# The product of the probabilities with the context as three fp32r terms, with the low part made on VectorE

## The chip, the cores and the metric

The kernel runs on one core of one Trainium2 chip. The metric is device time in microseconds (us), the median of several executions. A profile of one execution of the kernel stands behind every row below.

## What is computed

The program is four layers on x (4 batches, 256 rows, 256 columns) with a context of 4 x 256 x 128: a state space layer, a quantised feed-forward layer, a cross attention with 16 heads of 128, and a mixture of 8 experts. The change lies in the attention. Cut to that:

```python
q = (hidden_states @ Wq).reshape(B, Sq, H, D)
k = (encoder_hidden_states @ Wk).reshape(B, Skv, H, D)
v = (encoder_hidden_states @ Wv).reshape(B, Skv, H, D)
q = rmsnorm(q, gq)
k = rmsnorm(k, gk)
scores = jnp.einsum('bqhd,bkhd->bhqk', q, k) * scale
attn = jax.nn.softmax(scores, axis=-1)
out = jnp.einsum('bhqk,bkhd->bqhd', attn, v)
out = out.reshape(B, Sq, H * D)
return out @ Wo
```

The kernel folds Wv and Wo of each head into one matrix G (128 x 256) beforehand. So a head multiplies its probabilities with the raw context first (256 x 256 by 256 x 128, called U here), and U with G after that.

## The kernel before

The attention runs over 64 heads, numbered n = 0 to 63, 16 for each of 4 batches. A head passes through these steps, each named as in the code:

- `piece` (PE, by the helper `three`): a 128 x 512 stretch of the projections for four heads, as three fp32r products (high by high, high by low, low by high) that go through `L330`. There are 64 pieces, two of keys (3 matmuls) and two of queries (6 matmuls) for each group of four heads. ScalarE copies them out (`L782`), GpSimd squares them (`L1329`), VectorE sums (`L1111`, `L1114`), GpSimd takes the power (`L1340`) and scales (`L1344`).
- `piece_T`: four transposes (`L517`), copied out by VectorE (`L1127` or `L1129`).
- `scores`: two fp32 matmuls (`L527`); VectorE finds the row maxima (`head_max`, `L1135`, `L1140`), ScalarE takes the exponentials (`softmax`, `L789`, two of 128x256), VectorE the reciprocal of the sums (`head_recip`, `L1145`), GpSimd scales (`normalise`, `L1349`).
- `probs_T`: four transposes (`L537`) into bank 2 or 3 of PSUM; ScalarE copies all 128x512 of it out in one instruction (`PT_half`, `L797`).
- `values`: two fp32 matmuls of 128x256 (`L550`) give U in bank 4; VectorE copies it out (`U_out`, `L1151`).
- `project_out`: two fp32 matmuls with G (`L559`).

Every engine takes its instructions strictly in the order in which they are written. That order comes from `plan()`, which gives each step of each head a due time in heads, and from the table `AFTER`, which adds an offset for each engine; `in_order` sorts by the sum. On VectorE a head's turn runs `values` (copy of U), `head_max`, `piece_T`, `piece` sums, `scores` (reciprocal). Between these stand the steps of the other layers: for batches 1 to 3 the feed-forward layer of the next batch runs between the heads of the batch before (`f_up` on ScalarE is two Gelus of 128x512 and one of 128x1024, `L747` and `L752`, and a table load on each side; `f_round` on VectorE is `L1079` and `L1080`), and the routing of the experts (`m_...`). The experts' own products follow the last head; their `down` step (`L640`) also has fp32r matmuls of 128x256.

PE's `project_out(n)` waits for the copy of U(n), and `values(n)` for the copy of U(n-1), since U has one bank.

## Time and profile before

| what | value |
|---|---|
| time, median of 3 runs | 754.33 us (752.97 to 755.04) |
| span of the profiled execution | 750.3 us |
| PE busy with matmuls | 623.2 us (83%) |
| VectorE busy | 561.1 us (75%) |
| GpSimd busy | 385.4 us (51%) |
| ScalarE busy | 322.2 us (43%) |
| attention, first row maximum to last copy of U | 281.7 to 607.5 us |

The profiled execution's own time is not listed apart from its span. The median of the runs is 4.0 us above the span, which is what lies around it. Busy shares are means over stages with different limits, so a change in the attention is to be read from the rows of that stage. A matmul row's duration includes the way through the array, and rows overlap; the spacing of two rows is what a matmul costs its engine.

### The profile page before, as it was taken

The numbers are of one execution on the slowest core, as the hardware profiler recorded it, in microseconds if no ns is written. First come the engines' busy times: TensorE is split into PE (matmuls) and PEld (weight loads), VectorE is DVE, ScalarE is ACT, GpSimd is POOL, SyncE is SP. The second block draws the span as 40 slices with busy tenths as digits, with TensorE's granted clock in tenths as the row PEclk, the third lists the DMA queues.
The fourth block names the chain that finished last, engine by engine and source line by source line (L and its number), as shares of the span: only waits on it lengthen the run. The fifth ranks groups of instructions, "written<-read, shape, count | busy, mean of one in ns | idle before, by whom it ended". The sixth has DMA issues, their size and how long they took to land.

```text
span 750.3 us, 9077 instructions
## 1 busy us (share of the span) xinstructions
PE 623.2 (83%) x2889; PEld 455.3 (61%) x2896; DVE 561.1 (75%) x1013; ACT 322.2 (43%) x625; POOL 385.4 (51%) x326
## 2 busy tenths in 40 slices
PE   5827676666664676999999989999999989999996
PEld 4313232332222454887777867878888867777785
DVE  4899999989969767778689877996678565444432
ACT  3643232322223427444763558535544553333331
POOL 1534444445551267777775876668777312222232
PEclk9968988889986979999999999999999999999998
DMA  8300000400001000000000000020000020211001
GB/s 298 127 1 0 0 0 0 169 0 0 0 1 56 0 1 0 1 1 1 1 1 1 1 1 1 1 86 0 1 1 1 1 83 0 65 43 43 1 0 57
DMA packets 8063, 19.66 MB, mean 26 GB/s; under 512 B 1417, under 2 KB 4881, under 8 KB 7249
## 3 DMA queue, kind: packets, MB, share of 16 engines
q1 hardware_dynamic: 7936, 18.73, 7.2%
q8 instruction: 24, 0.39, 0.2%
q0 software_dynamic: 80, 0.36, 0.2%
q14 instruction: 23, 0.18, 0.1%
HBM read 18.04 MB, written 1.05 MB: 25 GB/s over the span
## 4 chain that ended last, share of the span: by engine, by line
PE 43%; DVE 32%; issue 12%; POOL 6%; ACT 5%; DMA 1%; SPq 0%; POOLq 0%; DVEq 0%; ACTq 0%
PE ps L330 15%; DVE work L983 8%; PE ps L640 5%; PE ps L527 5%; PE ps L550 5%; POOL work L1294 4%; PE ps L559 4%; DVE hs L1135 3%; DVE rr L1111 2%; ACT work L723 2%; PE ps L537 2%; PE ps L517 2%; PE ps L626 1%; DMA x<-in_x 1%; DVE st L869 1%
## 5 line engine op out<-in xcount | busy, mean ns | idle before, releaser
L1294 POOL TENSOR_TENSOR work<-work,bcz 128x1024 f32<-128x1024 f32 x31 | 80.2, 2586 | 95.1 <-DVE work L983 95.1
L789 ACT ACTIVATE work<-ps,hs,rq 128x256 f32<-128x256 f32 x128 | 71.2, 560 | 101.5 <-DVE hs L1140 99.2
L983 DVE TENSOR_TENSOR_SCAN work<-work 128x1024 f32<-128x1024 f32 x32 | 98.7, 3087 | 0.0
L388 PE MATMUL ps<-work,nwin 128*128 128x512 f32 x128 | 76.0, 726 | 16.1 <-POOL work L1294 10.6
L1360 POOL TENSOR_TENSOR rK<-work,rK 128x512 fp32r<-128x512 f32 (+1 forms) x28 | 36.1, 1288 | 96.2 <-ACT rK L837 96.2
L723 ACT ACTIVATE work<-ps,nacol 128x1020 f32<-128x1020 f32 x32 | 35.6, 1111 | 110.7 <-DVE work L983 104.0
L330 PE MATMUL ps<-rA 128*128 128x512 f32 (+1 forms) x304 | 78.9, 393 | 1.1 <-DVE x L1156 1.1
L1329 POOL TENSOR_TENSOR work<-work 128x512 f32<-128x512 f32 x64 | 66.8, 1044 | 22.3 <-ACT work L782 21.8
L1135 DVE TENSOR_REDUCE hs<-ps 128x2 f32<-128x512 f32 x64 | 44.0, 688 | 39.3 <-PE ps L527 38.8
L1349 POOL TENSOR_TENSOR work<-work,hs 128x512 f32<-128x512 f32 x64 | 66.6, 1041 | 11.8 <-DVE hs L1145 11.8
L401 PE MATMUL ps<-rA,sel 128*128 128x512 f32 x64 | 28.7, 534 | 52.1 <-ACT work L723 39.0
L559 PE MATMUL ps<-G,work 128*128 128x256 f32 x256 | 67.1, 385 | 2.1 <-DVE work L1151 1.6
L527 PE MATMUL ps<-stage 128*128 128x256 f32 x256 | 66.5, 383 | 0.0
L550 PE MATMUL ps<-work,ctxn 128*128 128x256 f32 x256 | 66.4, 382 | 0.0
L782 ACT COPY work<-ps 128x512 f32<-128x512 f32 x64 | 37.7, 588 | 59.7 <-PE ps L330 59.6
L330 PEld LDWEIGHTS ps<-rA 128*128 128x128 f32 (+1 forms) x304 | 54.5, 186 | 12.4 <-issue 1.7
L330 PE MATMUL ps<-rA,xT 128*128 128x512 f32 x192 | 57.2, 435 | 4.2 <-ACT bcz L747 1.7
L401 PEld LDWEIGHTS ps<-rA,sel 128*128 128x128 f32 x64 | 11.6, 219 | 79.4 <-ACT work L723 54.3
L1245 DVE TENSOR_TENSOR work<-ps,work 128x512 f32<-128x512 f32 (+1 forms) x28 | 19.4, 691 | 52.1 <-PE ps L330 52.1
L388 PEld LDWEIGHTS ps<-work,nwin 128*128 128x128 f32 x128 | 26.6, 223 | 50.0 <-POOL work L1294 28.1
L527 PEld LDWEIGHTS ps<-stage 128*128 128x128 f32 x256 | 48.5, 191 | 8.5
L550 PEld LDWEIGHTS ps<-work,ctxn 128*128 128x128 f32 x256 | 47.6, 190 | 6.1
(216 smaller groups left out, 1359.4 us busy)
## 6 DMA issues: line engine op xcount, KB each, us to landing
bcz<-in_moe SPq DMA_DIRECT2D x14, 384.0 KB, 3.1
stage<-in_w SPq DMA_DIRECT2D x2, 1024.0 KB, 9.8
G<-in_Wo SPq DMA_DIRECT2D x1, 2048.0 KB, 9.9
stage<-in_Wq SPq DMA_DIRECT2D x1, 2048.0 KB, 7.5
x<-in_x SPq DMA_DIRECT2D x1, 1024.0 KB, 8.3
cstage<-in_Wk SPq DMA_DIRECT2D x1, 1024.0 KB, 10.9
stage<-in_WvT SPq DMA_DIRECT2D x1, 1024.0 KB, 4.7
out<-work SPq DMA_DIRECT2D x4, 256.0 KB, 2.2
```

What stands on the lines that cost most here:

```text
L330: last = pe.matmul(out, a, r, start=(n == 0), stop=(n == len(terms) - 1))
L388: last = pe.matmul(ps[:, 6 + hf, :], nwin[:, P - CH - CH * jj:2 * P - CH - CH * jj], hC[t % 3][:, 512 * hf:512 * hf + 512], start=(jj == 0 ...
L527: last = pe.matmul(ps[:, n % 2, qt * S:qt * S + S], qT[:, G_ % RING, a, qt * P:qt * P + P], kT[:, G_ % RING, a, :], start=True, stop=True)
L550: last = pe.matmul(ps[:, 4, 0:S], ctxn[:, 2 * b + kt, :], PT[n % 3][:, kt, :], start=(kt == 0), stop=(kt == 1))
L559: last = pe.matmul(ps[:, 5, qt * DM:qt * DM + DM], Us[n % 3][:, qt * P:qt * P + P], G[:, h, :], start=(h == 0 and qt == 0), stop=(h == H - ...
L723: act.activation(dA[t % 2].rearrange("p (b l) -> p b l", b=B)[:, :, 1:S], ps[:, 0:2, :].rearrange("p a (b l) -> p (a b) l", b=2)[:, :, 1:S ...
L789: act.activation(Pb[n % 4][:, qt, :], ps[:, n % 2, qt * S:qt * S + S], ACT.Exp, bias=hs[:, n % 4, 2 + qt:3 + qt], scale=rq[:, (n // GRP) % ...
L983: dve.tensor_tensor_scan(hb[t % 2], dA[t % 2], dBu[t % 2], 0.0, ALU.mult, ALU.add).then_inc(s["scan_done"], 1)
L1135: dve.tensor_reduce(hs[:, n % 4, 0:2], ps[:, n % 2, :].rearrange("p (a k) -> p a k", a=2), AX.X, ALU.max).then_inc(s["hmax"], 1)
L1294: pool.tensor_tensor(hC[t % 3], hb[t % 2], Cs, ALU.mult).then_inc(s["hc_done"], 1)
L1329: pool.tensor_tensor(psq[p % 2], praw[p % 4], praw[p % 4], ALU.mult).then_inc(s["psq_done"], 1)
L1349: pool.tensor_tensor(Pb[n % 4], Pb[n % 4], hs[:, n % 4, 6:8].unsqueeze(2).to_broadcast([P, 2, S]), ALU.mult).then_inc(s["pnorm_done"], 1)
```

## The change

The probabilities go to the product as a high and a low part, and so does the context. `values` becomes the helper `three` on 128x256 tiles: six fp32r matmuls a head in place of two fp32 ones. ScalarE's copy out of PSUM (`PT_half`) now rounds to fp32r and gives the high part; a new VectorE step, `PT_low`, subtracts it from the same PSUM bank and gives the low part. `values(n)` waits for both, and `probs_T(n)` waits for `PT_low(n-2)` where it waited for the copy. The context is split once, the high part by ScalarE (into `sel`, which is free after the state space layer), the low part by VectorE inside `w_low(0)`. In `AFTER`, ScalarE's `m_route` moves from -0.17 to 0.1, and VectorE gets `probs_T` at 0.7. The buffer that software-made DMA descriptors use is set to 2048 bytes to make room.

```diff
 AFTER = {
-    "act": {..., "a_lnT": 0.35, "m_route": -0.17,
+    "act": {..., "a_lnT": 0.35, "m_route": 0.1,
...
-    "dve": {"piece": 0.65, "head_max": 0.2, "scores": 0.715, "piece_T": 0.13, ...
+    "dve": {"piece": 0.65, "head_max": 0.2, "scores": 0.715, "probs_T": 0.7, "piece_T": 0.13, ...
...
+        PTr = sb("PTr", [P, 5, 512], F32R)
+        ctxnL = sb("ctxnL", [P, NT, DC], F32R)
...
-        PT = [work[:, 5120 + 512 * i:5632 + 512 * i].rearrange("p (k q) -> p k q", k=2) for i in range(3)]
+        PTH = [PTr[:, i, :].rearrange("p (k q) -> p k q", k=2) for i in range(3)]
+        PTL = [PTr[:, 3 + i, :].rearrange("p (k q) -> p k q", k=2) for i in range(2)]
+        ctxnH = sel
...
             def probs_T(n):
                 pe.wait_ge(s["pnorm_done"], n + 1)
                 if n >= 2:
-                    pe.wait_ge(s["PT_evac"], n - 1)
+                    pe.wait_ge(s["PT_low"], n - 1)
...
-                pe.wait_ge(s["PT_evac"], n + 1)
+                pe.wait_ge(s["PT_high"], n + 1)
+                pe.wait_ge(s["PT_low"], n + 1)
                 if n >= 1:
                     pe.wait_ge(s["U_evac"], n)
-                for kt in range(2):
-                    last = pe.matmul(ps[:, 4, 0:S], ctxn[:, 2 * b + kt, :], PT[n % 3][:, kt, :], start=(kt == 0), stop=(kt == 1))
-                last.then_inc(s["U_done"], 1)
+                three(pe, ps[:, 4, 0:S], [(ctxnH[:, 2 * b + kt, :], ctxnL[:, 2 * b + kt, :], PTH[n % 3][:, kt, :], PTL[n % 2][:, kt, :])
+                                          for kt in range(2)]).then_inc(s["U_done"], 1)
...
             def f_stat(b):
                 if b == 0:
+                    act.wait_ge(s["ld_ctxn"], 48)
+                    act.wait_ge(s["ubc_done"], ST)
+                    act.copy(ctxnH[:, :, :], ctxn[:, :, :]).then_inc(s["cn_split"], 1)
                     act.wait_ge(s["ld_wq"], 16)
-                    act.wait_ge(s["ubc_done"], ST)
...
-                act.copy(PT[n % 3].rearrange("p k q -> p (k q)"), ps[:, 2 + n % 2, :]).then_inc(s["PT_evac"], 1)
+                act.copy(PTH[n % 3].rearrange("p k q -> p (k q)"), ps[:, 2 + n % 2, :]).then_inc(s["PT_high"], 1)
...
+                    dve.wait_ge(s["cn_split"], 1)
+                    dve.tensor_tensor(ctxnL[:, :, :], ctxn[:, :, :], ctxnH[:, :, :].bitcast(F32), ALU.subtract).then_inc(s["cn_split"], 1)
...
+            def PT_low(n):
+                dve.wait_ge(s["PT_high"], n + 1)
+                if n >= 2:
+                    dve.wait_ge(s["U_done"], n - 1)
+                dve.tensor_tensor(PTL[n % 2].rearrange("p k q -> p (k q)"), ps[:, 2 + n % 2, :],
+                                  PTH[n % 3].rearrange("p k q -> p (k q)").bitcast(F32), ALU.subtract).then_inc(s["PT_low"], 1)
...
-    nc = bacc.Bacc("TRN2", target_bir_lowering=False, num_devices=1)
+    nc = bacc.Bacc("TRN2", target_bir_lowering=False, num_devices=1, dynamic_dma_scratch_size=2048)
```

How this stands in the order of the engines is shown at three places. The first is VectorE around `f_round(4)`, at about 377 us of the trace of before. Before, from the row sum of a piece on:

```order
L1114 TENSOR_SCALAR rr<-rr 128x4
L1027 RECIPROCAL q<-q 128x1
L1028 SCALAR_TENSOR_TENSOR q<-q 128x1
L1074 TENSOR_TENSOR q<-q,k 128x1
L1145 RECIPROCAL hs<-hs 128x2
L1079 TENSOR_SCALAR bcz<-bcz,q 128x1024
L1080 TENSOR_SCALAR bcz<-bcz 128x1024
L1151 COPY work<-ps 128x256
L1135 TENSOR_REDUCE hs<-ps 128x2
```

VectorE at the same place, after the change (the lines of the changed kernel are 6 to 15 higher: L1153 is the reciprocal, L1159 `PT_low`, L1166 the copy of U, L1143 the maximum):

```order
L1122 TENSOR_SCALAR rr<-rr 128x4
L1033 RECIPROCAL q<-q 128x1
L1034 SCALAR_TENSOR_TENSOR q<-q 128x1
L1082 TENSOR_TENSOR q<-q,k 128x1
L1153 RECIPROCAL hs<-hs 128x2
L1159 TENSOR_TENSOR PTr<-ps,PTr 128x512
L1087 TENSOR_SCALAR bcz<-bcz,q 128x1024
L1088 TENSOR_SCALAR bcz<-bcz 128x1024
L1166 COPY work<-ps 128x256
L1143 TENSOR_REDUCE hs<-ps 128x2
```

`PT_low(16)` stands right behind the reciprocal, ahead of `f_round` and of the copy of U(15). For every head up to 61 the step stands behind the reciprocal of head n+2 (in three of them with the short copy of `m_cwT` between the two).

The second place is ScalarE around the first `m_route`, at about 395 us. Before (L789 is the exponentials, L802 `m_route`, L797 the copy of the transposed probabilities, L782 that of a piece):

```order
L789 ACTIVATE work,hs<-ps,hs,rq 128x256 x2
L802 ACTIVATE work<-ps,work 128x8 x2
L797 COPY work<-ps 128x512
L782 COPY work<-ps 128x512
L789 ACTIVATE work,hs<-ps,hs,rq 128x256 x2
```

ScalarE after the change (L795 is the exponentials, L803 the high part, L808 `m_route`, L788 the copy of a piece):

```order
L795 ACTIVATE work,hs<-ps,hs,rq 128x256 x2
L803 CAST PTr<-ps 128x512
L808 ACTIVATE work<-ps,work 128x8 x2
L788 COPY work<-ps 128x512
L795 ACTIVATE work,hs<-ps,hs,rq 128x256 x2
```

The high part now stands ahead of the routing's exponentials and no longer behind them.

The third place is PE in the last heads, where no pieces are left. Before (L537 transposes the probabilities, L559 `project_out`, L550 `values`):

```order
L537 MATMUL ps<-ident,work 128x128 x4
L559 MATMUL ps<-G,work 128x256 x2
L550 MATMUL ps<-work,ctxn 128x256 x2
L559 MATMUL ps<-G,work 128x256 x2
L550 MATMUL ps<-work,ctxn 128x256 x2
```

PE after the change (L541 the transposes, L563 `project_out`, L334 the helper `three`, L531 the scores):

```order
L541 MATMUL ps<-ident,work 128x128 x4
L563 MATMUL ps<-G,work 128x256 x2
L334 MATMUL ps<-PTr,sel 128x256 x2
L334 MATMUL ps<-PTr,ctxnL 128x256
L334 MATMUL ps<-PTr,sel 128x256 x2
L334 MATMUL ps<-PTr,ctxnL 128x256
L531 MATMUL ps<-stage 128x256 x2
```

Six matmuls stand where two stood; the order of the steps on PE is the same.

## Rows read from the trace of the kernel before

**Rows 1.** The page: busy time of the engines, and the ending chain by engine.
```profile
PE 623.2 (83%) x2889; PEld 455.3 (61%) x2896; DVE 561.1 (75%) x1013; ACT 322.2 (43%) x625; POOL 385.4 (51%) x326
...
PE 43%; DVE 32%; issue 12%; POOL 6%; ACT 5%; DMA 1%; SPq 0%; POOLq 0%; DVEq 0%; ACTq 0%
```

**Rows 2.** Windows: start:end, length; busy PE, PEld, DVE, ACT, POOL; granted clock.
```profile
280.00:300.00 20.00, 13.30 (x64) 9.79 (x64) 15.48 (x34) 15.92 (x31) 14.65 (x15) 0.91 0.00 0
...
386.00:472.00 86.00, 81.92 (x455) 67.38 (x456) 71.89 (x199) 48.69 (x115) 62.33 (x64) 1.00 0.00 1
```

**Rows 3.** Chain in order of time: start, length, what; fp32, then fp32r spacings.
```profile
526.09 0.86 PE ps L550 x4
...
644.06 1.62 PE ps L640 x12
645.68 2.75 PE ps L330 x12
```

**Rows 4.** One line's instructions: durations in ns, minimum/median/maximum; the split of xT.
```profile
L775 ACT CAST xT<-ps x4: 586/600/602, 260.5 to 508.3; 128x512 fp32r<-128x512 f32 x4
...
L1103 DVE TENSOR_TENSOR xT<-ps,xT x4: 691/692/693, 261.1 to 508.9; 128x512 fp32r<-128x512 f32 x4
```

**Rows 5.** Timeline at the context's split: start, length, engine, instruction.
```profile
239.50 2.36 DVE L1055 TENSOR_TENSOR rA<-stage,rA 128x1024 fp32r<-128x1024 f32 x2
```

**Rows 6.** Timeline of one steady head; [idle before <-releaser].
```profile
522.25 0.58 ACT L797 COPY work<-ps 128x512 f32<-128x512 f32 x1
...
522.83 0.42 DVE L1151 COPY work<-ps 128x256 f32<-128x256 f32 x1 [0.18 <-PE ps L550]
...
524.39 0.69 DVE L1135 TENSOR_REDUCE hs<-ps 128x2 f32<-128x512 f32 x1 [1.13 <-PE ps L527]
```

**Rows 7.** Chain at two reciprocals (L1145), each followed by another VectorE instruction.
```profile
432.56 0.07 DVE hs L1145
432.64 0.22 DVE work L1151
...
439.79 0.06 DVE hs L1145
```

**Rows 8.** Timeline at heads 0, 14 and 16, beside the Gelu steps.
```profile
297.28 0.69 DVE L1135 TENSOR_REDUCE hs<-ps 128x2 f32<-128x512 f32 x1 [2.81 <-PE ps L527]
...
369.07 0.58 ACT L797 COPY work<-ps 128x512 f32<-128x512 f32 x1
369.20 0.17 DVE L1145 RECIPROCAL hs<-hs 128x2 f32<-128x2 f32 x1 [1.00 <-ACT work L789]
...
377.42 0.17 DVE L1145 RECIPROCAL hs<-hs 128x2 f32<-128x2 f32 x1
...
377.50 0.73 DVE L1079 TENSOR_SCALAR bcz<-bcz,q 128x1024 f32<-128x1024 f32 x1
...
378.27 0.69 DVE L1080 TENSOR_SCALAR bcz<-bcz 128x1024 bf16<-128x1024 f32 x1
...
378.88 0.42 DVE L1151 COPY work<-ps 128x256 f32<-128x256 f32 x1
...
380.31 0.57 ACT L797 COPY work<-ps 128x512 f32<-128x512 f32 x1
...
381.32 1.03 PE L559 MATMUL ps<-G,work 128*128 128x256 f32 x4
```

**Rows 9.** Timeline of one of the last heads.
```profile
591.24 0.69 DVE L1135 TENSOR_REDUCE hs<-ps 128x2 f32<-128x512 f32 x1 [0.37 <-PE ps L527]
...
593.26 0.58 ACT L797 COPY work<-ps 128x512 f32<-128x512 f32 x1
...
593.48 0.42 DVE L1151 COPY work<-ps 128x256 f32<-128x256 f32 x1
...
594.27 0.69 DVE L1135 TENSOR_REDUCE hs<-ps 128x2 f32<-128x512 f32 x1 [0.37 <-PE ps L527]
```

**Rows 10.** The page, DMA issues: what, queue, count, size, us to landing.
```profile
xT<-in_esel POOLq DMA_DIRECT2D x1, 352.0 KB, 4.0
```

More of the change, by code:

```diff
@@ L118 @@
 AFTER = {
-    "act": {"piece": 0.13, "scores": 0.4, "probs_T": 0.5, "f_up": 0.22, "f_stat": -0.28, "G": 0.69, "a_lnT": 0.35, "m_route": -0.17,
+    "act": {"piece": 0.13, "scores": 0.4, "probs_T": 0.5, "f_up": 0.22, "f_stat": -0.28, "G": 0.69, "a_lnT": 0.35, "m_route": 0.1,
             "x_split": 0.06, "w_split": 0.25, "gate": 0.55, "cw": 0.4},
-    "dve": {"piece": 0.65, "head_max": 0.2, "scores": 0.715, "piece_T": 0.13, "values": 0.39, "project_out": 0.08, "f_xqT": 0.1,
+    "dve": {"piece": 0.65, "head_max": 0.2, "scores": 0.715, "probs_T": 0.7, "piece_T": 0.13, "values": 0.39, "project_out": 0.08, "f_xqT": 0.1,
             "f_hT": 0.16, "f_down": 0.32, "a_lnT": 0, "m_T": 0.23, "m_route": 0.38, "m_cwT": -0.15, "x_split": 0.6, "w_split": 0.03,
@@ L272, in build @@
                      "fst fpow fnorm fxl fscale fq fqT_done fqT_evac mm1_done g1_done fact fpow2 fhq fT_done fT_evac mm2_done "
-                     "x2_done prs prv_done G_done G_evac wk_split wqh wql "
+                     "x2_done cn_split prs prv_done G_done G_evac wk_split wqh wql "
                      "aln apow axn axT_done axTH axTL piece_done raw_done psq_done pnorm pT_done pT_evac "
-                     "sc_done hmax exps hrec pnorm_done PT_done PT_evac U_done U_evac y_done x3_done "
+                     "sc_done hmax exps hrec pnorm_done PT_done PT_high PT_low U_done U_evac y_done x3_done "
                      "mln mpow mxn mxT_done mxT_evac cwz rl_done rneg rexp cw_ready cwT_done cwT_evac cwc xmh xml wsplit wsplitL "
@@ L544, in values @@
                     pe.wait_ge(s["G_evac"], H // 2)
-                    pe.wait_ge(s["ld_ctxn"], 48)
-                pe.wait_ge(s["PT_evac"], n + 1)
+                    pe.wait_ge(s["cn_split"], 2)
+                pe.wait_ge(s["PT_high"], n + 1)
+                pe.wait_ge(s["PT_low"], n + 1)
                 if n >= 1:
                     pe.wait_ge(s["U_evac"], n)
-                for kt in range(2):
-                    last = pe.matmul(ps[:, 4, 0:S], ctxn[:, 2 * b + kt, :], PT[n % 3][:, kt, :], start=(kt == 0), stop=(kt == 1))
-                last.then_inc(s["U_done"], 1)
+                three(pe, ps[:, 4, 0:S], [(ctxnH[:, 2 * b + kt, :], ctxnL[:, 2 * b + kt, :], PTH[n % 3][:, kt, :], PTL[n % 2][:, kt, :])
+                                          for kt in range(2)]).then_inc(s["U_done"], 1)
             def project_out(n):
@@ L633, in down @@
                     pe.wait_ge(s["exps"], 2 * 16 * B)
-                    pe.wait_ge(s["PT_evac"], 16 * B)
+                    pe.wait_ge(s["PT_low"], 16 * B)
                 for tt in range(4):
@@ L1254, in weighted @@
                     dve.tensor_tensor(hm_, ps[0:rows, 6, :], hm_, ALU.mult).then_inc(s["m2_done"], 1)
-            mine = dict(x1=x1, piece=piece_stats, head_max=head_max, scores=head_recip, piece_T=piece_evac, values=U_out,
+            mine = dict(x1=x1, piece=piece_stats, head_max=head_max, scores=head_recip, probs_T=PT_low, piece_T=piece_evac, values=U_out,
                         project_out=y_ready, f_stat=f_stat, f_norm=f_norm, w_low=w_low, f_quant=f_quant, f_xqT=f_xqT, f_peak=f_peak,
```

## The prediction, made before the changed kernel was run

> **What bounds the kernel now.** I read the page first: PE has 83% of the span and 43% of the chain that ended last, VectorE 75% and 32% of the chain [rows 1]. So neither engine alone sets the end, and the question is which of the two it is at each place where something is added or taken. The windows come next. In 16 heads of the middle (386 to 472 us) PE shows 81.9 us of 86.0 and VectorE 71.9, at a granted clock of 1.00, which is the 2.4 GHz level [rows 2]. VectorE has 14.1 us free there, 0.88 us a head. Last come the chain in order of time and the timeline, to see where that free time lies. In a plain head it lies in one piece ahead of the row maximum: 1.13 us of waiting for the scores [rows 6]. Where the feed-forward layer and the routing run between the heads, there is none: the chain goes through VectorE from one instruction to the next [rows 7].
>
> **What the change does to PE.** A head's values cost 4 rows in 0.86 us now, 0.216 us each, two rows to an fp32 matmul [rows 3]. Six fp32r matmuls take their place. The nearest price for 128x256 in fp32r is the experts' down step: 12 in 1.62 us, 0.135 us each [rows 3], so 0.81 us a head. The gain is 0.055 us a head. It counts only in heads whose chain is on PE, which I read as 42 of 64, so 2.3 us. The other bound comes from the wider fp32r matmuls, 12 of 128x512 in 2.75 us or 0.229 us each [rows 3]: half of that for half the columns is 0.115 us, so 0.69 us a head and a gain of 0.17 us, 7.3 us in 42 heads. Half of an fp32 row's 0.216 us would be 0.108 us, 0.65 us a head and a gain of 0.22 us, 9.1 us in all. I take 0.135, because that row has this very shape and weights that also change at each matmul.
>
> The Trainium skill, FP8 and Floating Point Precision, section TensorE Precision Notes, says that true FP32 takes four passes of the array. An estimate from that page, three passes in place of four, would make the head 0.65 us and the gain 9 us. The trace's down step disagrees with so plain a rule, since its 0.135 us is 62% of 0.216 us and not half of it.
>
> **What it does to ScalarE.** The copy of 128x512 becomes a rounding one: 0.60 us by L775 against 0.58 us now [rows 4, 6]. ScalarE has 37 us free in those 86 [rows 2], so I cost the 0.02 us at nothing. The context's high part is one more copy ahead of the idle time after the state space layer, also nothing. The move of `m_route` behind the copy matters only in that the new VectorE step doesn't wait for it. The smaller descriptor buffer touches the one transfer that GpSimd issues, 352 KB that land in 4.0 us [rows 10] ahead of the experts' part; nothing.
>
> **What it does to VectorE.** `PT_low` is a subtraction of 128x512 with one operand in PSUM and an fp32r result. L1103 is the same instruction: 0.69 us [rows 4]. There are 64, so 44 us of work go onto an engine that has 0.88 us a head free. I go through the places by what ends the wait there.
>
> (a) The split of the context adds one subtraction of 128x1024 inside a run of VectorE work without a gap; L1055 does the same in 2.36/2, so 1.2 us [rows 5], fully on the path.
>
> (b) Plain heads. The new step can start when the high part is there: 522.25 + 0.58 + 0.07 = 522.90. It ends at 523.59, the copy of U at 524.02, and the next row maximum starts at 524.39 [rows 6]. The 1.13 us of waiting hide it, with 0.37 us left. Cost nothing; if that cover is gone, 0.7 us a head.
>
> (c) Heads at which the chain of before passes on VectorE across the place of the new step. At the reciprocals at 432.56 and 439.79 us the chain goes straight on in VectorE [rows 7]. I find 16 such heads: n = 3, 10, 11, 17, 18, 20, 21, 26, 27, 33, 34, 36, 37, 49, 52 and 53. Each gets 0.69 us and a hand-over, 0.70: 11.2 us. This is a lower bound in kind, as the path of before is still there and gets longer.
>
> (d) The Gelu steps. On ScalarE the two Gelus of `f_up` stand between the exponentials and the copy. VectorE's reciprocal of head 18 is at 377.42, but the copy of head 16 ends only at 380.31 + 0.57 = 380.88 [rows 8]. Before, nobody on VectorE waited for it. Now `PT_low(16)` does, and behind it are queued `f_round` (0.73 and 0.69 us), the copy of U(15) and all later maxima; PE's `project_out(15)` waits for that copy. It is 380.88 + 0.07 + 0.69 + 1.42 + 0.42 = 383.5 us, and `project_out(15)` started at 381.32 [rows 8]: 2.2 us late. Two heads earlier, `PT_low(14)` waits for the copy that ends at 369.65, 0.35 us behind the reciprocal, and takes 0.69 us itself; with the 0.1 us that remains of head 13's wait this shifts the exponentials and so the Gelus by about 1.2 us. Together 3.4 us. The pattern comes again in the next batch (n = 29 to 32), so 6.8 us. At n = 0 the same wait, some 3.4 us and then 0.69 and 1.42 us of work, is partly hidden by 2.81 us of idle time ahead of the maximum at 297.28 [rows 8]; about 1.3 us come through. The bounds are nothing (PE takes other work in between) and 2 x 4.5 us.
>
> (e) The last heads have no pieces, and a head takes 594.27 - 591.24 = 3.03 us. Now a loop closes in VectorE's order: the maximum at 591.24, the copy on ScalarE until 593.84, then 0.07 + 0.69 for the low part, 0.42 for the copy of U, and the next maximum not before 595.05 [rows 9]. That is 3.81 us in place of 3.03, three times: 2.3 us. The two heads before, with a longer turn, get less, and a slack between the copy of U and its user takes some of it back: 2.5 us in all.
>
> **The sum.** 1.2 + 11.2 + 6.8 + 1.3 + 2.5 - 2.3 = 20.7 us. The span of the profiled execution was 750.3 us, so 771.0 us. The median of the runs stood 4.0 us above that span, so I forecast 775.0 us.
>
> **Rivals.** First, the waits of (d) and (e) don't spread: PE and GpSimd have buffers for two to four heads between them, and what waits has slack. Then only (a), (c) and the gain count: 10.1 us, 764.5 us. For it: outside the listed places PE's rows hardly wait. Against it: the copy of U has one bank, so PE can run no more than one step ahead.
>
> Second, the fp32r matmuls are cheaper: at 0.115 us the gain is 7.3 us and not 2.3, which gives 770 us, and at 0.108 us it is 9.1 us, which gives 768 us. The second of these is what the Trainium skill's four passes come to (FP8 and Floating Point Precision, TensorE Precision Notes).
>
> Third, the other side: the idle time of VectorE takes up all of it. 16 heads need 16 x 0.69 = 11.0 us and 14.1 us are free [rows 2]. If delays of up to 3 us travel to the next idle piece before they reach PE, only the gain is left, and the time is 754.3 + 1.2 - 2.3 = 753.2 us; with the cheaper matmul, 748 us. It decides from the point at which PE has at least 3 us of other work at every place of (c). Against it speaks that the chain of before already goes through VectorE there, so PE is out of work at those places now.
>
> Fourth, the stalls grow beyond the sum, since waits of (d) make later ones late, and PE, less busy, is granted less clock: from 280 to 300 us it was busy for 13.3 of 20 us and the clock was 0.91 [rows 2]. A tenth of that on half of the 300 us of heads, and one more wait of 3 us, come to some 10 us more: 785 us.
>
> **How the numbers follow.** The forecast's own case (769 to 782 us) gets 0.52, the first rival 0.20, the second 0.09, the third 0.09 and the fourth 0.10. The range reaches from 759 us, below the first rival, to 784 us; what is outside is the third rival and most of the fourth. A measurement of this kernel can tell about 0.3% (2.3 us) from no change. Faster by more than that is half of the third rival plus a little, 0.06; within it 0.05; slower 0.89.
>
> **What would show it.** In the profile of the changed kernel, `PT_low` should show 64 rows of 0.69 us, and idle time ahead of it put down to ScalarE's copy, some 3 us long next to each Gelu step. The six matmuls should be spaced 0.135 us. PE's `project_out` should wait for the copy of U where it didn't before. The last heads should come every 3.8 us. 16 heads of the middle should take about 94 us in place of 86.0. The experts' part after 610 us should not change. I am wrong if VectorE's share rises while the 16 heads stay at 86 us, or if the matmuls are spaced at 0.11 us.

## The result and the profile after

The changed kernel takes 787.83 us (787.01 to 789.42, 4 runs) against 753.65 us (752.38 to 755.04) for the kernel before on the same chip. The ratio is 1.0459, 95% interval 1.0441 to 1.0478: 34.2 us slower, where 20.7 us were forecast. The profiled execution has a span of 785.2 us; before it was 750.3 us. The profiled execution of the change took 787.01 us, so some 1.8 us lie around a span. The 4.0 us between the span of before and its median are this and the distance of that one execution from the median.

The page of the changed kernel, busy time and the ending chain by engine; it answers to [rows 1]:

```profile
PE 629.4 (80%) x3017; PEld 462.4 (59%) x3024; DVE 606.5 (77%) x1078; ACT 323.0 (41%) x626; POOL 385.4 (49%) x326
...
DVE 38%; PE 30%; issue 15%; ACT 10%; POOL 5%; DMA 1%; POOLq 0%; DVEq 0%; ACTq 0%; SPq 0%
```

VectorE is busy 45.4 us more, about the 44 us of 64 `PT_low` and the 1.2 us of the context's split. PE's part of the chain falls from 43% to 30%, VectorE's rises from 32% to 38% and ScalarE's from 5% to 10%. So the end is now set by a path that goes round several engines.

The windows cut the attention at the row maxima of heads 0, 16, 32, 48 and 63. The columns are start:end, length, busy time of PE, PEld, DVE, ACT and POOL, and the granted clock (1.00 is the 2.4 GHz level, and the time below it is spent at 1.2 GHz). The first two stretches of the kernel before (the next two last 81.8 and 63.9 us, and 153.0 us follow):

```profile
281.70:365.60 83.90, 74.41 (x404) 61.37 (x405) 63.69 (x163) 46.81 (x110) 61.81 (x62) 0.98 0.00 1
365.60:451.60 86.00, 81.92 (x455) 67.38 (x456) 71.89 (x199) 48.73 (x117) 62.29 (x63) 1.00 0.00 1
```

And the changed kernel (its last stretch is 153.7 us):

```profile
283.40:373.70 90.30, 76.70 (x435) 64.34 (x436) 72.84 (x176) 47.34 (x110) 61.11 (x62) 0.92 0.00 1
373.70:474.40 100.70, 85.03 (x487) 70.39 (x487) 85.14 (x216) 48.52 (x116) 61.76 (x64) 0.95 0.00 1
474.40:564.30 89.90, 79.68 (x474) 67.47 (x474) 78.36 (x194) 44.62 (x111) 59.37 (x60) 0.98 0.05 18
564.30:631.50 67.20, 62.81 (x378) 53.97 (x376) 54.66 (x141) 31.07 (x88) 41.80 (x42) 1.00 0.00 1
```

The four stretches grow by 6.4, 14.7, 8.1 and 3.3 us. What stands ahead of head 0 and behind head 63 grows by 1.7 and 0.7 us. The 16 heads of the middle take 100.7 us where the forecast said 94. Their clock fell to 0.95.

The chain in order of time shows a plain pair of heads (start, length, what), as [rows 3] does for before:

```profile
553.30 1.40 PE ps L334 x9
554.69 0.86 PE ps L531 x4
...
556.43 0.86 PE ps L563 x4
557.30 1.40 PE ps L334 x9
...
610.70 0.72 PE ps L334 x6
```

Here PE still is the path. Six matmuls of a head's values cost 0.72 us where nothing else is in the group, 0.12 us each. A head with a piece of keys takes 557.30 - 553.30 = 4.00 us. Before, it took 526.09 - 521.93 = 4.16 us, from the row of [rows 3] and the chain's row one head earlier:

```profile
521.93 0.86 PE ps L550 x4
```

So in such a head the PE part of the change does what it was made to do, and gains 0.16 us. That leaves 0.70 of the 0.86 us for the six matmuls, 0.117 us each.

Next to a Gelu step it looks otherwise. The timeline of VectorE and PE around head 18, with the idle time ahead of an instruction in brackets; L1159 is `PT_low(16)`, L1087 and L1088 `f_round`, L1166 the copy of U(15), L563 `project_out(15)`:

```profile
389.83 0.57 ACT L803 CAST PTr<-ps 128x512 fp32r<-128x512 f32 x1
...
390.43 0.69 DVE L1159 TENSOR_TENSOR PTr<-ps,PTr 128x512 fp32r<-128x512 f32 x1 [3.33 <-ACT PTr L803]
...
391.04 1.51 DVE L1087 TENSOR_SCALAR bcz<-bcz,q 128x1024 f32<-128x1024 f32 x1
...
391.95 1.49 POOL L1364 TENSOR_TENSOR work<-work,hs 128x512 f32<-128x512 f32 x1
392.58 1.41 DVE L1088 TENSOR_SCALAR bcz<-bcz 128x1024 bf16<-128x1024 f32 x1
393.91 0.41 DVE L1166 COPY work<-ps 128x256 f32<-128x256 f32 x1
...
394.38 2.07 PE L563 MATMUL ps<-G,work 128*128 128x256 f32 x4 [3.37 <-DVE work L1166]
```

VectorE stands still for 3.33 us and then does `PT_low`, `f_round` and the copy, while PE waits 3.37 us. Two things here were not in the forecast. `f_round` takes 1.51 and 1.41 us where it took 0.73 and 0.69 [rows 8]. It runs beside GpSimd instructions here. In the trace of before the second half of it did too, beside one that started at 378.35 us, and there it was GpSimd's instruction that took 1.51 us. And the four matmuls of `project_out` take 2.07 us where they took 1.03 [rows 8], because the clock fell to half while PE stood still. The windows of the changed kernel, same columns:

```profile
384.00:390.00 6.00, 4.20 (x21) 3.14 (x21) 2.92 (x9) 4.89 (x9) 3.04 (x3) 1.00 0.00 0
390.00:396.00 6.00, 2.63 (x13) 2.07 (x12) 5.23 (x7) 4.06 (x8) 2.48 (x2) 0.83 0.00 0
396.00:402.00 6.00, 6.00 (x42) 5.17 (x39) 5.37 (x14) 1.42 (x4) 3.79 (x5) 0.89 0.00 0
```

The view of waits adds them up (us in total, times, longest):

```profile
DVE PTr L1159 <- ACT PTr L803: 24.6, 32, 4.0
...
PE ps L563 <- DVE work L1166: 21.1, 23, 3.4
```

The second of these was 2.7 us in the run without `PT_low` (first experiment). In the whole view no wait of PE is put down to `PT_low` itself. So neither `values(n)` nor `probs_T(n)`, which now wait for it, shows as held up by it directly: the loss goes through what is queued behind it on VectorE.

### The profile page after: what moved, and what is told of

Its sections match the earlier page's. It is cut to its first block, busy times and chain, and to the rows that moved or that the text cites. A ratio compares the mean times of both kernels' runs of the same rounds, so it can differ in the third digit from the quotient of the medians.

```text
span 785.2 us, 9462 instructions
## 1 busy us (share of the span) xinstructions
PE 629.4 (80%) x3017; PEld 462.4 (59%) x3024; DVE 606.5 (77%) x1078; ACT 323.0 (41%) x626; POOL 385.4 (49%) x326
## 4 chain that ended last, share of the span: by engine, by line
DVE 38%; PE 30%; issue 15%; ACT 10%; POOL 5%; DMA 1%; POOLq 0%; DVEq 0%; ACTq 0%; SPq 0%
PE ps L334 14%; DVE work L989 7%; PE ps L644 5%; POOL work L1309 4%; DVE hs L1143 4%; PE ps L563 3%; ACT work L795 2%; PE ps L531 2%; DVE work L1166 2%; DVE rr L1119 2%; ACT work L727 2%; DVE PTr L1159 1%; ACT PTr L803 1%; DVE st L875 1%; PE ps L630 1%
## 5 line engine op out<-in xcount | busy, mean ns | idle before, releaser
L795 ACT ACTIVATE work<-ps,hs,rq 128x256 f32<-128x256 f32 x128 | 71.2, 560 | 132.4 <-DVE hs L1148 130.2
L563 PE MATMUL ps<-G,work 128*128 128x256 f32 x256 | 71.4, 403 | 21.2 <-DVE work L1166 21.1
L334 PE MATMUL ps<-rA 128*128 128x512 f32 (+1 forms) x304 | 78.9, 393 | 1.1 <-DVE x L1171 1.1
L1344 POOL TENSOR_TENSOR work<-work 128x512 f32<-128x512 f32 x64 | 66.9, 1045 | 23.9 <-ACT work L788 23.8
L1364 POOL TENSOR_TENSOR work<-work,hs 128x512 f32<-128x512 f32 x64 | 68.5, 1071 | 14.1 <-DVE hs L1153 14.1
L531 PE MATMUL ps<-stage 128*128 128x256 f32 x256 | 67.3, 386 | 0.0
L563 PEld LDWEIGHTS ps<-G,work 128*128 128x128 f32 x256 | 45.2, 196 | 32.0 <-DVE work L1166 27.7
L1159 DVE TENSOR_TENSOR PTr<-ps,PTr 128x512 fp32r<-128x512 f32 x64 | 43.8, 684 | 24.7 <-ACT PTr L803 24.6
L788 ACT COPY work<-ps 128x512 f32<-128x512 f32 x64 | 37.6, 588 | 61.1 <-PE ps L334 61.0
L334 PEld LDWEIGHTS ps<-rA 128*128 128x128 f32 (+1 forms) x304 | 54.5, 186 | 12.4 <-issue 1.7
L334 PE MATMUL ps<-PTr,sel 128*128 128x256 f32 x256 | 60.0, 327 | 0.0
L405 PEld LDWEIGHTS ps<-rA,sel 128*128 128x128 f32 x64 | 11.9, 224 | 78.8 <-ACT work L727 55.3
L334 PE MATMUL ps<-rA,xT 128*128 128x512 f32 x192 | 54.0, 419 | 4.9 <-ACT bcz L751 2.4
L1355 POOL TENSOR_TENSOR rv<-rr,nhalf 128x4 f32<-128x4 f32 x32 | 32.3, 1010 | 49.6 <-DVE rr L1122 49.3
```

The source lines that it names most:

```text
L334: last = pe.matmul(out, a, r, start=(n == 0), stop=(n == len(terms) - 1))
L405: last = pe.matmul(ps[:, hf, :], sel[:, j, :], XD[:, g, 512 * hf:512 * hf + 512], start=True, stop=True)
L531: last = pe.matmul(ps[:, n % 2, qt * S:qt * S + S], qT[:, G_ % RING, a, qt * P:qt * P + P], kT[:, G_ % RING, a, :], start=True, stop=True)
L563: last = pe.matmul(ps[:, 5, qt * DM:qt * DM + DM], Us[n % 3][:, qt * P:qt * P + P], G[:, h, :], start=(h == 0 and qt == 0), stop=(h == H - ...
L795: act.activation(Pb[n % 4][:, qt, :], ps[:, n % 2, qt * S:qt * S + S], ACT.Exp, bias=hs[:, n % 4, 2 + qt:3 + qt], scale=rq[:, (n // GRP) % ...
L1159: dve.tensor_tensor(PTL[n % 2].rearrange("p k q -> p (k q)"), ps[:, 2 + n % 2, :], PTH[n % 3].rearrange("p k q -> p (k q)").bitcast(F32), ...
```

## The experiments

All medians are compared with 787.83 us for the change. The kernel before had medians of 752.67 to 754.14 us beside them, depending on the chip, and 753.65 beside the change. So a difference between two of these medians carries up to 1.5 us that no edit made; where it matters, the difference by the ratios is given too. Some reasons below rest on lengths of stretches from one profiled execution of each:

| profile | heads 0-16 | 16-32 | 32-48 | 48-63 |
|---|---|---|---|---|
| before | 83.9 | 86.0 | 81.8 | 63.9 |
| the change | 90.3 | 100.7 | 89.9 | 67.2 |
| no low part | 82.5 | 85.2 | 80.4 | 62.5 |
| waits only | 86.1 | 91.8 | 84.8 | 63.4 |
| row sum, no waits | 85.6 | 92.8 | 86.4 | 65.0 |
| full width in the 16 listed heads | 85.3 | 92.3 | 85.9 | 63.8 |
| full width in the other 48 | 89.1 | 96.6 | 90.6 | 66.1 |
| high part ahead of the Gelus | 87.0 | 98.4 | 86.1 | 67.1 |
| both moves | 86.9 | 98.1 | 85.3 | 67.6 |

The stretch ahead of head 0 took 281.7 to 287.2 us in these profiles. Its length doesn't follow the edits (the longest is the run without the low part), so differences of spans, and perhaps of medians, carry up to 5.5 us that are not the attention's.

### No low part at all

```diff
-                pe.wait_ge(s["PT_low"], n + 1)
...
-                three(pe, ps[:, 4, 0:S], [(..., PTH[n % 3][:, kt, :], PTL[n % 2][:, kt, :])
+                three(pe, ps[:, 4, 0:S], [(..., PTH[n % 3][:, kt, :], PTH[n % 3][:, kt, :])
...
-            mine = dict(..., scores=head_recip, probs_T=PT_low, piece_T=piece_evac, ...
+            mine = dict(..., scores=head_recip, piece_T=piece_evac, ...
```

> The changed kernel without PT_low: no instruction and no wait on VectorE, and the six matmuls read the high part in place of the low one, so the output lacks the low part of the probabilities. Measures what the six fp32r matmuls and the split of the context are worth alone. Both theories: 753.65 + 1.2 - 0.155 for each head whose end is on PE (the plain heads of the changed kernel take 4.00 us where they took 4.16), some 45 of them: 748 us. With 0.055 us a head, as forecast from the down step, it would be 752.5 us.

Measured: 750.62 us (750.03 to 752.06), ratio 0.9957, interval 0.994 to 0.9973. The groups by line of this run:

```profile
L562 PE MATMUL ps<-G,work 128*128 128x256 f32 x256 | 67.3, 385 | 2.8 <-DVE work L1165 2.7
```

Six fp32r matmuls, the rounding copy and the split of the context alone make the kernel 3 us faster, between the two times that were expected. From the first maximum to the last the profile has 5.0 us less (315.6 to 310.6 us), but 5.5 us more ahead of head 0. All of the loss, 37.2 us from here to the change, is `PT_low` with its waits.

### The wait alone

`PT_low` is one column wide: the same waits and the same place, hardly any work. The product reads the high part twice.

```diff
-                dve.tensor_tensor(PTL[n % 2].rearrange("p k q -> p (k q)"), ps[:, 2 + n % 2, :], ...
+                dve.tensor_tensor(PTL[n % 2][:, 0, 0:1], ps[:, 2 + n % 2, 0:1], ...
```

> The changed kernel with PT_low cut to one column (its waits and its signal stay, the six matmuls read the high part in place of the low one; the low part is left out). Theory 1: the waits for the high part carry most of the loss; 787.8 less 16 places x 0.7 and some shorter stalls, about 773 us. Theory 2: without the work nothing is lost; about 750 us.

Measured: 764.73 us (764.18 to 765.56), ratio 1.0144 (1.0127 to 1.0161). The waits, with an instruction of 0.15 us behind each, cost 14.1 us over the run without the step; the time lies between those of the two theories. Its rows:

```profile
DVE PTr L1159 <- ACT PTr L803: 25.2, 32, 3.9
...
PE ps L563 <- DVE work L1166: 9.4, 13, 2.1
```

VectorE waits as long as in the change (24.6 us), but PE's wait for the copy of U is 9.4 us and not 21.1.

### The work alone, twice

First a subtraction of 128x576 with both operands in SBUF, then a row sum of 128x512 from SBUF, in the place of `PT_low` and without its wait for ScalarE (the one for `values(n-2)` stays); nobody uses or awaits the result, and the product reads the high part twice. The second edit:

```diff
-                dve.wait_ge(s["PT_high"], n + 1)
...
-                dve.tensor_tensor(PTL[n % 2].rearrange("p k q -> p (k q)"), ps[:, 2 + n % 2, :], ...
+                dve.tensor_reduce(dmy[:, :], ctxn[:, 0:4, :], AX.X, ALU.add).then_inc(s["PT_low"], 1)
```

> The changed kernel with PT_low's work but without its wait: VectorE subtracts 128x576 of the context from itself at the same place (0.7 us), waiting for nothing but itself, and nobody waits for it; the matmuls read the high part in place of the low one, so the low part is left out. Theory 1: 748 + 16 x 0.7 + little, about 760 us. Theory 2: near the changed kernel, over 780 us.

> The changed kernel with other work at PT_low's place: a row sum of 128x512 from SBUF (0.68 us, an instruction whose length GpSimd has not changed in any run), which waits for nobody and for which nobody waits; the six matmuls read the high part in place of the low one, so the low part is left out. The first work-only run (787.4 us) used a subtraction that took 0.81 us in the mean and lengthened its neighbours. Theory L (the load alone): 778 us or more. Theory W (the waits bring the rest): about 762 us, which is the 750.6 us without the step and 16 x 0.7 us. Theory M (both, overlapping): 766 to 777 us.

Measured: 787.44 us (786.88 to 789.19), ratio 1.0452 (1.0434 to 1.047), for the subtraction; 771.54 us (769.59 to 772.12), ratio 1.0256 (1.0237 to 1.0275), for the row sum. The two differ by 15.9 us, of which (0.81 - 0.67) x 64 = 9 us are their own lengths. The groups by line of the run with the subtraction:

```profile
L1344 POOL TENSOR_TENSOR work<-work 128x512 f32<-128x512 f32 x64 | 70.6, 1104 | 19.4 <-ACT work L787 19.4
...
L1159 DVE TENSOR_TENSOR PTr<-ctxn 128x576 fp32r<-128x576 f32 x64 | 51.7, 808 | 0.0
```

and of the changed kernel:

```profile
L1344 POOL TENSOR_TENSOR work<-work 128x512 f32<-128x512 f32 x64 | 66.9, 1045 | 23.9 <-ACT work L788 23.8
...
L1159 DVE TENSOR_TENSOR PTr<-ps,PTr 128x512 fp32r<-128x512 f32 x64 | 43.8, 684 | 24.7 <-ACT PTr L803 24.6
```

The subtraction with two operands in SBUF takes 0.81 us in the mean and up to 1.48, and GpSimd's products get longer too. `PT_low` itself, with one operand in PSUM, is never over 0.69 us. So the first run, in the range of theory 2, measured contention as well and is no clean price. The row sum (0.67 us each) is a cleaner one: 20.9 us over the run without the step (22.5 by the ratios), in the range of theory M. Waits and work come to 14.1 + 20.9 = 35.0 us of the 37.2. That sum holds for the whole only; the next experiment shows that place by place it doesn't.

### In which heads the work costs

`PT_low` at full width only in the 16 heads of term (c), and then only in the other 48; one column elsewhere, the waits in all 64. The product reads the high part twice.

```diff
+                w_ = 512 if n in (3, 10, 11, 17, 18, 20, 21, 26, 27, 33, 34, 36, 37, 49, 52, 53) else 1
-                dve.tensor_tensor(PTL[n % 2].rearrange("p k q -> p (k q)"), ps[:, 2 + n % 2, :], ...
+                dve.tensor_tensor(PTL[n % 2].rearrange("p k q -> p (k q)")[:, 0:w_], ps[:, 2 + n % 2, 0:w_], ...
```

> The run with waits only (764.7 us), with PT_low at full width in the 16 heads that the prediction listed as lying on the chain (3, 10, 11, 17, 18, 20, 21, 26, 27, 33, 34, 36, 37, 49, 52, 53), one column elsewhere; the matmuls read the high part in place of the low one. If the term of the sum was right: 764.7 + 11.2 = 776 us. If each of these costs more than its length (stalls, clock): over 778 us.

> The counterpart: PT_low at full width in the 48 heads that the prediction did not list, one column in the 16 listed ones; the matmuls read the high part in place of the low one. If only the listed heads carry the work's cost, with the last heads' 2.5 us beside: about 767 us. If the shortfall lies in heads that were not on the chain of before but came onto it: 773 us or more.

Measured: 768.70 us (766.22 to 769.78), ratio 1.0211 (1.0182 to 1.0239), for the listed heads; 784.23 us (781.57 to 784.96), ratio 1.0415 (1.0386 to 1.0444), for the others. Over the run with the waits alone that is 4.0 us for 16 heads and 19.5 us for 48 (5.0 and 20.4 by the ratios). The first time lies below all that was expected, the second in the range for work that costs in heads which were not on the chain.

Where these costs lie can be read from the row maxima, one a head (`L1135` before, `L1143` in the change). `PT_low(n)` stands between the maxima of heads n+2 and n+3. The table adds up, for the profiled execution of each run, the lengths from maximum to maximum by place: the six next to the Gelu steps (heads 2 to 4, 18 to 20, 34 to 36), the 14 others in which a listed `PT_low` stands (n = 17 and 33 stand next to a Gelu step), the plain heads 44 to 51, the last ones 56 to 63, and the 29 that are left. Each length comes from one execution, but the same place in two batches mostly agrees to 0.02 us (with the waits alone, 8.86 us twice from head 18 to 19 and from 34 to 35). The last column is what (c), (d) and (e) of the forecast put there, without its 1.2 us for the context's split and its gain on PE.

| place | before | no low part | waits only | row sum | listed | other 48 | the change | forecast, added |
|---|---|---|---|---|---|---|---|---|
| next to the Gelus, 6 | 39.2 | 39.2 | 44.7 | 41.6 | 45.7 | 53.1 | 53.0 | 7.1 |
| listed, 14 | 80.6 | 80.3 | 82.0 | 88.8 | 87.9 | 84.2 | 88.7 | 9.8 |
| the rest, 29 | 140.4 | 137.7 | 145.4 | 144.4 | 140.0 | 148.5 | 149.3 | 2.4 |
| plain, 7 | 31.2 | 30.1 | 30.1 | 30.1 | 30.1 | 30.1 | 30.1 | 0 |
| last, 7 | 24.2 | 23.3 | 23.9 | 24.9 | 23.6 | 26.5 | 27.0 | 2.5 |
| all 63 | 315.6 | 310.6 | 326.1 | 329.8 | 327.3 | 342.4 | 348.1 | 21.8 |

In plain heads the step costs nothing in any of these runs. Of the 16.3 us that the other 48 cost over the waits alone, 8.4 lie next to the Gelus and 2.6 in the last heads. The listed heads cost 5.9 us in their own places, and the run is so cheap because it loses 5.4 us less in the rest. Most of that is the clock. The windows from the maximum of head 14 to that of head 16, waits alone and then the listed heads:

```profile
357.89:370.97 13.08, 11.37 (x54) 8.83 (x56) 7.13 (x18) 8.05 (x18) 8.49 (x9) 0.87 0.00 1
```

```profile
360.26:371.62 11.36, 9.73 (x55) 7.82 (x56) 6.25 (x19) 8.02 (x17) 7.96 (x8) 1.00 0.00 1
```

Heads 30 to 32 show the same lengths and clocks, so 3.4 us come from where PE's clock fell and not from the price of the work. Nor do the two prices add up in the heads: 1.2 and 16.3 us are 17.5, against 22.0 from the waits alone to the change. That the medians add up (23.5 against 23.1 us) is in part luck. Next to the Gelus, waits (5.5 us) and row sums (2.5 us) come to 8.0 us apart and to 13.8 together, and in the listed places and the rest to 24.5 apart and 20.0 together. So the 35.0 us of the sum above hide two misfits against each other.

### The product back in fp32

`PT_low` stays, and the values are two fp32 matmuls again, on an unrounded copy.

```diff
-                three(pe, ps[:, 4, 0:S], [(ctxnH[...], ctxnL[...], PTH[...], PTL[...])
-                                          for kt in range(2)]).then_inc(s["U_done"], 1)
+                for kt in range(2):
+                    last = pe.matmul(ps[:, 4, 0:S], ctxn[:, 2 * b + kt, :], PT[n % 3][:, kt, :], start=(kt == 0), stop=(kt == 1))
+                last.then_inc(s["U_done"], 1)
```

> The changed kernel with the product back as two fp32 matmuls of the unsplit tiles; PT_low, its waits and the context's split stay, with nobody reading their results. Undoes the PE part alone. Both theories: PE's part is worth 0.155 us in heads that end on PE, which are few now: 788 to 793 us. If instead the six matmuls were what slows the kernel, it would fall clearly below 787 us.

Measured: 785.55 us (784.32 to 785.75), ratio 1.0415 (1.0387 to 1.0442). The dearer product isn't slower as a whole, rather 2 us faster, where 788 to 793 us were expected. That doesn't mean that the six matmuls slow the kernel by themselves. In the plain heads 44 to 51 it does cost its 0.16 us a head: they take 31.2 us, as before the change, and not 30.1. So the fp32r terms gain there with `PT_low` in place too. What gives more back lies elsewhere, above all between the maxima of heads 30 and 32 (11.9 us in place of 14.5), where this run's clock is 1.00 and the change's 0.80. Why the clock stays up there in this run is open.

### PE kept busy through the stalls

The scores of heads 14 and 30 run three times and the transposes of heads 17 and 33 seven times. The values are the same; PE only has more to do where it would stand still.

```diff
-                for qt in range(2):
+                for qt in (0, 1) * (3 if n in (14, 30) else 1):
...
-                for kt in range(2):
+                for kt in (0, 1) * (7 if n in (17, 33) else 1):
```

> The changed kernel with PE kept busy in its four longest stalls: the scores of heads 14 and 30 are computed three times and the transposes of heads 17 and 33 seven times, with the same values, in 1.7 and 2.6 us in which PE waits for VectorE now (stalls of 2.4 and 3.4 us). Theory C (the clock): the stalls are followed by stretches at half clock (20 us of them between 300 and 520 us), and these cost time. Then the half-clock stretches at 359, 394, 459 and 496 us are gone and the time falls by 3 to 6 us. Theory D (VectorE sets the pace there): the time stays within 1.5 us of 787.8, or rises, though the clock is better.

Measured: 783.66 us (783.29 to 784.22), ratio 1.0416 (1.0396 to 1.0436), so 4.2 us faster with more work (3.2 by the ratios), as theory C has it. The windows of heads 0 to 16 and 16 to 32:

```profile
283.80:374.10 90.30, 78.46 (x445) 65.52 (x444) 72.71 (x176) 47.37 (x110) 61.10 (x62) 0.92 0.00 1
374.10:471.20 97.10, 85.39 (x521) 71.30 (x519) 84.56 (x215) 48.50 (x116) 61.69 (x64) 1.00 0.01 1
```

Where the clock rose from 0.95 to 1.00, the stretch went from 100.7 to 97.1 us; where it stayed at 0.92, nothing changed. In heads 32 to 48 it rose from 0.98 to 1.00 for only 0.1 us (89.9 to 89.8). Of the 3.6 us, 2.6 lie between the maxima of heads 30 and 32 (14.5 to 11.9 us). So the halved clock is worth 3 to 4 us of the loss, most of it at one place.

### Other places for the same steps

Four runs move the step by an offset. The high part ahead of the Gelus on ScalarE; `PT_low` just ahead of the copy of U on VectorE, behind `f_round`; both; and `PT_low` behind the next row maximum.

```diff
-    "act": {..., "probs_T": 0.5, ...
+    "act": {..., "probs_T": 0.295, ...
```

```diff
-    "dve": {..., "probs_T": 0.7, ...
+    "dve": {..., "probs_T": 0.985, ...
```

The last run has 1.2 in the place of 0.985.

> The changed kernel with one number moved: ScalarE's high part goes ahead of the Gelus of f_up (its offset 0.5 becomes 0.295). Theory 1 (the waits): the loss beyond the work itself comes from VectorE waiting some 3.3 us for the high part at the Gelu steps, with PE stalled behind it and its clock halved after the stall. Then these five waits go, and the time falls from 787.8 by 12 to 18 us, to about 773 us, with no stretch at half clock between 310 and 760 us. Theory 2 (the load): VectorE is simply full, and 44 us more work cost what they cost wherever they wait. Then the time stays within 3 us of 787.8.

> The changed kernel with PT_low right ahead of the copy of U (0.7 becomes 0.985), so behind f_round, f_peak and routing steps that stood behind it, but still ahead of the copy of U and the maximum. Theory 1 (what it holds up): only f_round and its collision with GpSimd are relieved, the copy of U still waits: 780 to 785 us. Theory 2 (the load): 787 us.

> The changed kernel with both moves at once: the copy of the high part stands ahead of the Gelus on ScalarE, and PT_low stands behind f_round and just ahead of the copy of U on VectorE. Alone the first gave 779.51 us (8.3 less than the change), the second 780.60 us (7.2 less). If the two take away different costs (the first the wait for the Gelus, the second what is queued behind PT_low), they add up: 787.8 - 8.3 - 7.2 = 772.3 us. If both take away the same wait, one beside the Gelu steps, the result is that of the better one alone, 779.5 us, within 1.5 us. In both readings the work of 64 subtractions stays, so that it isn't under 765 us, and no order of these steps beats the kernel before (753.7 us): even without any PT_low the time was 750.6 us, 3 us of room for 44 us of work.

> The changed kernel with PT_low half a head later in VectorE's order (0.7 becomes 1.2: behind the copy of U, the row maximum and the copy of the transposed piece, ahead of the piece's sums). The work-only run, as slow as the changed kernel, speaks for the load; this asks how much of the loss hangs on where the load stands. Theory 1 (what it holds up): the copy of U and the maximum no longer stand behind the wait and the work, so PE and ScalarE go on; the time falls to about 765 us, and the last heads come every 3.0 us again. Theory 2 (the load): VectorE has as much to do and the time stays above 780 us.

| place | median (range), us | ratio (interval) |
|---|---|---|
| high part ahead of the Gelus | 779.51 (778.16 to 780.26) | 1.0346 (1.0329 to 1.0363) |
| `PT_low` behind `f_round` | 780.60 (778.68 to 781.59) | 1.0352 (1.032 to 1.0385) |
| both | 777.66 (777.02 to 779.28) | 1.0326 (1.0302 to 1.035) |
| `PT_low` behind the next maximum | 812.11 (810.04 to 813.56) | 1.0777 (1.0748 to 1.0807) |

With the high part first, VectorE's wait for it falls from 24.6 to 7.6 us in all, as the waits of that run show:

```profile
DVE PTr L1159 <- ACT PTr L803: 7.6, 28, 0.6
```

That gives 8.3 us, less than theory 1 and more than theory 2 had. With `PT_low` behind `f_round`, the long wait stays (19.6 us in all) but holds less, for 7.2 us. The timeline of VectorE and GpSimd there:

```profile
383.35 0.73 DVE L1087 TENSOR_SCALAR bcz<-bcz,q 128x1024 f32<-128x1024 f32 x1
384.12 0.69 DVE L1088 TENSOR_SCALAR bcz<-bcz 128x1024 bf16<-128x1024 f32 x1
384.20 1.51 POOL L1359 TENSOR_TENSOR work<-work,rv 128x512 f32<-128x512 f32 x1
...
386.77 0.69 DVE L1159 TENSOR_TENSOR PTr<-ps,PTr 128x512 fp32r<-128x512 f32 x1 [1.95 <-ACT PTr L803]
```

`f_round` is back at 0.73 and 0.69 us. Here GpSimd's instruction is the one that gets longer, 1.51 us where its median is 1.04. Both moves together give 10.2 us and not 15.5, between the sum and the better one alone, so most of what they take away is the same. It is the best place found and still 24.0 us over the kernel before. The last place costs 24.3 us more, where less was expected: `PT_low` then stands behind the maximum and the copy of the piece, so the values wait for it. The chain in order of time of that run:

```profile
549.01 1.41 PE ps L334 x9
...
553.02 0.89 issue
553.90 2.35 PE ps L334 x12
```

and its timeline at the second of these products:

```profile
553.13 0.68 DVE L1159 TENSOR_TENSOR PTr<-ps,PTr 128x512 fp32r<-128x512 f32 x1
```

`PT_low` ends at 553.81 us and the values start at 553.90. The head takes 553.90 - 549.01 = 4.89 us in place of 4.00.

## Why the prediction was wrong, step by step

The direction held, the size didn't: 34.2 us where 20.7 were forecast, and the time lies above the upper end of the range.

**The step that failed is the nothing at which (b) and (c) put the work in every head outside the list of 16.** The forecast read one plain head, whose 1.13 us of waiting hide `PT_low`, and let it stand for every head in which the chain of before doesn't pass on VectorE. For plain heads it is right: `PT_low` fits in, the head takes 4.00 us, with 0.34 us left ahead of one maximum:

```profile
555.59 0.69 DVE L1143 TENSOR_REDUCE hs<-ps 128x2 f32<-128x512 f32 x1 [0.34 <-PE ps L531]
```

In the listed heads the price of (c) was near too: their 14 own places cost 8.4 us over the run without the step, where the forecast had 9.8. But the 29 places that are neither, for which it had 2.4 us of (d), cost 11.6 us. The run with the work in the unlisted heads alone says the same: 19.5 us over the waits, where (c) has none.

What was not read is how unevenly VectorE's free time lies. The 0.88 us a head are a mean over 16 heads. The windows between the maxima of heads 20 and 25 of the kernel before:

```profile
387.24:415.87 28.63, 27.58 (x159) 22.33 (x158) 26.89 (x82) 11.84 (x34) 18.86 (x21) 1.00 0.00 1
```

and in the changed kernel:

```profile
401.93:434.27 32.34, 28.78 (x179) 23.90 (x178) 31.03 (x87) 11.73 (x34) 20.18 (x21) 1.00 0.00 1
```

VectorE is busy for 26.89 of 28.63 us there, and the five `PT_low` lengthen the stretch by 3.7 us, somewhat more than their own 5 x 0.69 = 3.45 us. The forecast had listed three of them, for 2.1 us. One chain of before passes through one engine at a time, so it can't name every place at which VectorE has no room.

Another part is lost in the short turns behind long ones, in which a delay is made up. The maxima of heads 13 and 14, before and after:

```profile
351.57 0.68 DVE L1135 TENSOR_REDUCE hs<-ps 128x2 f32<-128x512 f32 x1
...
354.23 0.68 DVE L1135 TENSOR_REDUCE hs<-ps 128x2 f32<-128x512 f32 x1
```

```profile
358.17 0.68 DVE L1143 TENSOR_REDUCE hs<-ps 128x2 f32<-128x512 f32 x1
...
361.73 0.68 DVE L1143 TENSOR_REDUCE hs<-ps 128x2 f32<-128x512 f32 x1
```

The turn ahead of them takes 8.4 us in both kernels. They came 2.66 us apart and come 3.56 us apart now. Heads 29 and 41 show the same (2.65 and 2.75 us, now 3.56), 2.6 us in all. Another 2.6 us, in heads 30 to 32, go with the clock, as the run with PE kept busy shows. How the remainder is shared out between full stretches and delays that meet the next one, no run separates.

A second part of the same mistake is the loop of (e). The forecast saw it only in the last heads. The chain of the changed kernel has it among the heads of the middle, where PE has been held up:

```profile
434.35 0.61 DVE hs L1143
434.98 0.17 DVE hs L1148
...
435.64 0.74 ACT work L795 x3
436.38 0.49 ACT PTr L803
436.89 0.04 DVE PTr L1159
...
437.50 0.41 DVE work L1166
437.91 0.61 DVE hs L1143
```

From one maximum to the next it takes 3.56 us: maximum, exponentials, high part, `PT_low`, copy of U. In the whole trace of the change no two maxima are nearer than 3.55 us; with the waits alone the least is 3.04, before the change 2.65. That leaves little to catch up with where PE needs 4.00.

**Term (d), the waits at the Gelus, had the right mechanism and place and was too small.** The idle time of 3.33 us ahead of `PT_low(16)` is the one worked out (377.42 + 0.17 to 380.95, 3.4 us). The six places next to the Gelus cost 13.8 us over the run without the step, where the forecast had 7.1 (2 x 2.2, 1.3 at n = 0, and 1.4 for the listed n = 17 and 33); the waits alone cost 5.5 of them and 15.5 us in all heads. Left out was `f_round` at twice its length: 2.92 us in place of 1.42 at each of the three Gelu steps, up to 4.5 us.

**The clock.** PE, once stalled, got 0.95 in heads 16 to 32 and 0.92 in heads 0 to 16 (0.98 before), and filling PE's stalls gave 4.2 us back. The fourth rival had this mechanism and the nearest time, 785 us, with a chance of 0.10. That nearness is luck: its 10 us were a rough guess at the clock and one more wait, and 33 of the 37 us stay without the clock.

**The matmuls.** The forecast took 0.135 us, the row of the experts' down step; they cost 0.117 to 0.12 us, near the other bound of 0.115. A plain head gains 0.16 us (4.16 to 4.00). The second rival had the size nearly right, but its time fell, because the losses on VectorE swallow that gain outside the plain heads. The Trainium skill (FP8 and Floating Point Precision, TensorE Precision Notes) counts four passes for true FP32. An estimate from that page puts three fp32r terms at three quarters of the price; the trace has 0.70 to 0.72 against 0.86 us, 81 to 84%, somewhat more.

**The last heads** were nearly right, by two errors against each other. The turn is 3.56 us and not 3.81, since the hand-overs overlap, but it holds for more heads; the chain has five in a row from 613.72 to 631.53. Heads 56 to 63 grew by 2.8 us over the kernel before, or 3.7 over the run without the step, where 2.5 were forecast.

**The ends.** The split of the context (1.2 us) can't be told from the 5.5 us by which the stretch ahead of head 0 varies between profiles. The experts' part didn't change: 153.7 against 153.0 us.

**The other rivals.** Rival one (waits don't spread, 764.5 us) and rival three (idle time takes it all, 753.2 us) are out: the waits spread, and idle time was free room in the plain heads but not where the other layers' steps run.

## What to carry to other kernels

Idle time on an engine off the bottleneck is not free everywhere because one steady turn has room for the new step. Take the engine's busy time turn by turn and not as a mean: the room lay in plain heads here, and there it was free indeed. In short turns idle time also makes up delays, so ask how fast the engine can run when it is behind. When a sum of parts agrees with the whole, look whether it does so place by place. Look for the loop that a new step closes (here maximum, exponentials, copy, subtraction, copy, maximum) and compare its length with the bottleneck's turn in all stretches, not only at the end. A step that waits for another engine goes behind what doesn't need it, and a cheap test (take the step out, make it one column wide, put unrelated work in its place) tells the most that any placing could win before one looks for the place.

## What was not expected of the hardware

- An fp32r matmul of 128x256 cost 0.117 to 0.12 us here and 0.135 us in the experts' down step, with the same shape.
- Instructions of VectorE and GpSimd lengthen each other when they run side by side. `f_round`, one SBUF source, took 0.73 us, or 1.51 us beside a GpSimd instruction. Where it met one without getting longer, that one took 1.51 us in place of 1.04. So either of the two can pay; what decides it these rows don't show. The subtraction with two SBUF operands took 0.81 us in the mean and lengthened GpSimd's products from 1045 to 1104 ns; with one operand in PSUM it stayed within 0.665 to 0.693 us in all 64. The Trainium skill (GPSIMD Engine Reference, Specifications) says that the two contend when VectorE's instruction has two SBUF inputs or runs in a two-port mode. The trace agrees for the subtraction, and `PT_low`, with its operand in PSUM, fits in too; in which mode `f_round` ran no run here shows.
- The clock was at the lower level behind PE's stalls of 2.2 to 3.4 us, and PE did useful work more slowly for it: four matmuls of `project_out` in 2.07 us, against 1.03 [rows 8]. More work on PE made the kernel 4.2 us faster.
